# A four-layer graph network on one core: attention of all batches as one stream of head pairs, with the hops of the batch before and the first two layers of the batch behind it as its filler

**Trace summary.** The page is one execution under the profiler, slowest core; times in us unless marked ns, Lnnn a source line. Parts: engine busy times, 40 slices in busy tenths (PEclk is TensorE's granted clock), DMA queues, the critical chain, the costliest instruction groups (busy, mean ns, idle before and its releaser), DMA issues. The chain is left out here.

```text
span 2150.4 us, 40616 instructions
## 1 busy us (share of the span) xinstructions
PE 1627.0 (76%) x16627; PEld 1188.3 (55%) x16627; DVE 1335.9 (62%) x2895; ACT 1282.1 (60%) x1817; POOL 144.3 (7%) x168
## 2 busy tenths in 40 slices
PE   3575678797788868787788878778787977878655
PEld 2432565386545765466554774457653765447545
DVE  2244557667676666656676667666586676766633
ACT  2223677646783477826786377836776367836950
POOL 0000000001000100001000010001000010002001
PEclk8688689998999989998999989998899989999778
DMA  3100200103000120002001020002001030000100
GB/s 99 49 1 20 80 30 21 40 2 109 21 29 23 52 68 21 32 9 99 21 21 40 11 99 30 21 21 89 31 21 40 2 109 21 30 1 21 50 1 11
DMA packets 32416, 80.25 MB, mean 37 GB/s; under 512 B 4938, under 2 KB 14696, under 8 KB 32104
## 3 DMA queue, kind: packets, MB, share of 16 engines
q1 hardware_dynamic: 31080, 73.45, 9.9%
q0 software_dynamic: 1152, 4.19, 0.6%
HBM read 73.44 MB, written 4.19 MB: 36 GB/s over the span
## 5 line engine op out<-in xcount | busy, mean ns | idle before, releaser
L797 PE MATMUL QB<-ident,work 128*128 128x128 f32 x2048 | 312.7, 307 | 72.9 <-ACT work L1007 68.8
L1007 ACT ACTIVATE work<-work,ebias 128x1024 f32<-128x1024 f32 x256 | 293.6, 1147 | 76.4 <-DVE ebias L1328 75.5
L797 PEld LDWEIGHTS QB<-ident,work 128*128 128x128 f32 x2048 | 274.9, 161 | 111.4 <-ACT work L1007 83.9
L1310 DVE CUSTOM_DVE_ANT_0 work<-escore,sr 128x1024 f32<-128x1024 f32 x256 | 307.8, 1221 | 29.2 <-issue 13.0
L999 ACT ACTIVATE work<-work,sl 128x1024 f32<-128x1024 f32 x256 | 285.7, 1144 | 26.6 <-DVE zmax L1310 26.6
L871 ACT ACTIVATE work<-QB 128x1024 f32<-128x1024 f32 x256 | 259.7, 1015 | 7.4 <-DVE x L1413 4.5
L580 PE MATMUL R<-work,t_hi 128*128 128x128 f16 x2048 | 179.1, 222 | 5.3 <-DVE work L1096 5.1
L580 PE MATMUL R<-work,t_lo 128*128 128x128 f16 x1024 | 177.2, 222 | 0.0
L580 PEld LDWEIGHTS R<-work,t_hi 128*128 128x128 f16 x2048 | 161.6, 100 | 9.4 <-issue 3.7
L644 PE MATMUL QA<-ident,side 128*128 128x128 f32 x512 | 101.9, 364 | 85.3 <-DMA side<-in_adj 47.7
L1096 DVE TENSOR_TENSOR side<-side 128x512 f16<-128x512 f32 (+1 forms) x144 | 107.8, 749 | 91.3 <-ACT side L871 90.8
(11 more groups left out here) (207 smaller groups left out, 3609.4 us busy)
## 6 DMA issues: line engine op xcount, KB each, us to landing
side<-in_adj SPq DMA_DIRECT2D x64, 512.0 KB, 3.4
escore<-in_adj SPq DMA_DIRECT2D x64, 512.0 KB, 3.2
x<-in_x SPq DMA_DIRECT2D x8, 512.0 KB, 4.7
out<-x POOLq DMA_DIRECT2D x8, 512.0 KB, 4.6
work<-in_L_gnn_conv_w SPq DMA_DIRECT2D x1, 1088.0 KB
work<-in_L_gnn_w_ih SPq DMA_DIRECT2D x1, 384.0 KB
work<-in_L_gnn_w_hh SPq DMA_DIRECT2D x1, 192.0 KB
escore<-in_L_gnn_w_se SPq DMA_DIRECT2D x9, 1.5 KB
```

The source lines that it names most:

```text
L797: last = pe.transpose(q[:, col(j)], zbuf[:, h, col(j)], ident[:, :])
L1007: act.activation(zbuf[:, h, :], zbuf[:, h, :], ACT.Exp, bias=ebias[:, t, h:h + 1], scale=1.0, accum_out=rsum[:, t, h:h + 1])\
L1310: dve.tensor_tensor_reduce(out=zbuf[:, h, :], in0=e, in1=sr[:, h, :], scale=1.0, scalar=-3e38, op0=add, op1=mx, accum_out=zmax[:, t, h:h + ...
```

**Old kernel.**

- time, median of 3 runs (lowest to highest): 2149.53 us (2148.92 to 2152.52)
- the profiled execution's own time: 2152.23 us
- its span in the profile, mean granted TensorE clock: 2150.4 us, 0.887
- TensorE busy: 1627.0 us (76%)
- VectorE busy: 1335.9 us (62%)
- ScalarE busy: 1282.1 us (60%)

**Reference program.**

```python
# _L0: relu(x @ W[:d] + (A @ x) @ W[d:] + bias)
def _L1_gnn_ref(x, mask, w_se, ...):
    h = relu(bn(conv1d(xc, conv1_w, 0)))
    h = bn(conv1d(h, conv2_w, 8))
    x_conv = relu(h + xc).T
    s = x @ w_se.T + b_se
    dist = sq[:, :, None] + sq[:, None, :] - 2.0 * einsum('bnd,bmd->bnm', s, s)
    x_nmp = einsum('bnm,bmd->bnd', exp(-dist) * mask, relu(x @ w_msg.T + b_msg))
    # GRU cell of [x_conv, x_nmp] with state x: r, z, nn_
    return (1.0 - z) * nn_ + z * x
def _L2_gnn_ref(node_features, adjacency, W_proj, a_w, bias):
    scores = s_left[:, :, None, :] + s_right[:, None, :, :] + adjacency[..., None] * we
    scores = leaky_relu(scores, 0.2) + (NEG * (adjacency <= 1e-05))[..., None]
    agg = einsum('bijh,bjhd->bihd', softmax(scores, axis=2), h)
    return leaky_relu(node_features + agg + bias, 0.5)
def _L3_gnn_ref(h, adj, W, conv_w, conv_b):
    out = conv_w[0] * (curr := h @ W.T)
    for k in range(1, 4):
        curr = adj / row_sum @ curr
        out = out + conv_w[k] * curr
    return leaky_relu(out + conv_b[0], 0.2)
x = _layernorm(x + _L0(x, adj)); x = _layernorm(x + _L1(x, adj))    # "first layers"
x = _layernorm(x + _L2(x, adj)); x = _layernorm(x + _L3(x, adj))    # attention, hops
```

**Patch.** The cycles go. The attention of all batches becomes one stream of 128 head pairs, cut in quarters (`quarter`), and the filler is one list of steps with weights, by which the quarters are spread over it (`plan`). Beside the attention of batch b run now, in this order: the projection of b and the first products of batch b+1, the hops of batch b-1, the adjacency and first layers of batch b+1 through gates, norm and score vectors (`before_attention`, `handing_over`). The attention's product with its values comes one pair later than before. To keep all this apart, the PSUM banks get other tenants (QB only the attention's transposes, and R0 only its products; three half banks in turn the filler's), waits for a free bank are listed one by one (`FREE`), the gates are done in two halves, a hop starts on the first half of its vector, the adjacency has four buffers instead of two, the next x is loaded early a second time, and several SBUF buffers share space with others.

```diff
     }
     WHERE = {use: (key, j) for key, uses in USES.items() for j, use in enumerate(uses)}
+    THREE = ("QA0", "QA1", "R1")
+    BANK = {"h2": "QA", "first": "QA", "conv": "QA", "side": "R1", "dist": "R1", "mask": "QA1",
+            "nmp": "QA0", "turn1": "QA", "sl": "R1", "sr": "QA", "att": "R0",
+            "x3T": "QA", "h3": "QA"}
+    BANK |= {f"hop{k}_{g}": THREE[(2 * k + g) % 3] for k in range(3) for g in range(2)}
+    BANK |= {f"adj{j}": THREE[j % 3] for j in range(2 * T)}
+    BANK |= {f"l0_{c}": THREE[(2 * T + c) % 3] for c in range(4)}
+    BANK |= {use: ("R1", "QA1", "QA0")[j % 3] for j, use in enumerate(USES["gates"])}
+    BANK |= {f"pT{i}": f"QB{i % 2}" for i in range(T * H)}
...
-        gate_t, hid, cand = work[:, 0:2, :], work[:, 2, :], work[:, 3, :]
-
...
 
+        gate_t, cand, hid = side[:, 0:2, :], side[:, 2, :], side[:, 3, :]
...
-        h3, vk, wh = by_tile(work[:, 6, :]), by_tile(work[:, 7, :]), work[:, 8, :]
-        vk_hl = [work[:, i, :].bitcast(f16).rearrange("p (k t d) -> p k t d", k=2, t=T) for i in (9,)]
-        vk_hl.append(side[:, 2, :].bitcast(f16).rearrange("p (k t d) -> p k t d", k=2, t=T))
+        ADJ_SLOT = (0, 1, 3, 2)
+        x_early = by_tile(side[:, 1, :])
+        h3, vk, wh = by_tile(xT[:, :]), by_tile(fa[:, :]), xc[:, :]
+        vk2 = side[:, 2, :].bitcast(f16).rearrange("p (k t d) -> p k t d", k=2, t=T)
+        vk_hl = [(by_tile(c_hi[:, inner]), by_tile(c_lo[:, inner])), (vk2[:, 0, :, :], vk2[:, 1, :, :])]
...
+        FREE = {"h2": [("sr_made", 0, H)], "x0T": [("h2_made", -1, 1)], "y": [("x0T_lo", 0, 1)],
+                "x3T": [("y_lo_made", 2, 1), ("h2_made", 1, 1), ("hop_read", -1, 6)],
+                "h3": [("x3T_lo", 0, 1)],
+                "hop0_0": [("h3_made", 0, 1), ("vk_lo_made", 0, 1)],
+                "hop0_1": [("h3_made", 0, 1), ("vk_lo_made", 0, 1)],
+                "hop1_0": [("sl_made", 1, 1), ("hop_read", -1, 6)],
+                "hop1_1": [("hop_read", 0, 1)], "hop2_0": [("hop_read", 0, 2)],
+                "hop2_1": [("hop_read", 0, 3)],
+                "adj0": [("y_lo_made", 0, 1), ("hop_read", -2, 4)],
+                "adj1": [("y_lo_made", 0, 1), ("hop_read", -2, 5)],
+                "adj2": [("sl_made", -1, 1), ("hop_read", -2, 6)],
...
-        SLOW = {"x0T": 1, "x1T": 1, "aggregate_in": 1, "aggregate": 2, "conv1": 1, "conv2": 2}
+        SHIFT = {"project": (1, 1), "x0T": (1, 1), "aggregate_in": (1, 1), "adjacency": (0, 1),
+                 "aggregate": (0, 1), "norm0_b": (0, 0), "x1T": (1, 1), "conv1": (1, 1), "s_rows": (1, 1),
+                 "s_sum": (0, 1), "s_parts": (0, 0), "s_sides": (0, 0), "conv2": (0, 1), "conv2_b": (0, 1),
+                 "message_in": (0, 1), "message_in_b": (0, 1), "unit": (0, 1), "unit_halves": (0, 1),
+                 "received": (1, 1), "gate_h": (1, 1), "gate_r": (1, 1), "gate_n": (1, 1), "gate_z": (1, 1),
+                 "norm1": (1, 2), "x2T": (1, 1), "left": (1, 1), "s_right": (1, 1), "x3T": (1, 1),
...
-                both("", "norm2")
-                both("", "norm2_b")
-                both("gates")
-                if b is not None and a is not None:
-                    step("after_first", a, pa)
-                both("", "x3T")
-                both("gates_b", "h3")
-                both("gates_c")
-                both("candidate", "hop", 0, 0)
-                both("norm1")
-                both("norm1_b", "hop", 0, 1)
-                both("x2T", "hop", 1, 0)
-                both("project")
-                both("", "hop", 1, 1)
-                both("s_right")
-                start_attention("scores", 0)
-                start_attention("probs", 0)
-                start_attention("scores", 1)
-                both("", "hop", 2, 0)
-                start_attention("probs", 1)
-                both("", "hop", 2, 1)
-                both("", "finish")
...
+            def before_attention(b, then):
+
+                a, c = b + 1, b - 1
+                if a < B:
+                    then(("fetch", a, 0), ("fetch_x", a), w=5 if 0 <= b else 0)
+                elif b < B:
+                    then(w=5)
+                else:
+                    then(w=12)
+                if 0 <= b < B:
+                    then(("project", b))
+                if a < B:
+                    then(("x0T", a), w=2)
+                    then(("aggregate_in", a), ("fetch", a, 1))
+                if 0 <= c:
+                    then(("norm2", c))
+                    then()
+                    then(("norm2_b", c))
+                    then(w=0.5)
+                    then(("x3T", c))
+                    then()
+                    then(("h3", c))
+                    then()
+                    for k in range(3):
+                        if k == 1 and a < B:
+                            then(("fetch", a, 2), w=0)
+                        then(("hop_a", c, k), w=1.5)
+                        then(("hop_b", c, k, 0), ("hop", c, k, 0), w=1)
+                        then(("hop_b", c, k, 1), ("hop", c, k, 1), w=1)
+                    if a >= B:
+                        then()
+                        then(("finish", c))
+                        then(("finish_b", c))
+                if a >= B:
+                    return
                 for t in range(T):
+                    if t == 0:
+                        if c < 0:
+                            then(("fetch", a, 2))
+                        then(("fetch", a, 3))
+                    if t < 4:
+                        then(("adjacency", a, t), ("fetch", a, t + 4), w=0.6)
+                    else:
+                        then(("adjacency", a, t), w=0.6)
+                    if t == 1 and 0 <= c:
+                        then(("finish", c), w=0)
+                    if t == 3 and 0 <= c:
+                        then(("finish_b", c), w=0)
+                then(w=0.5)
+                for g in range(4):
+                    then(("aggregate", a, g))
+                then(w=0.5)
+                then(("norm0", a), w=2)
+                then(("norm0_b", a))
+                then(("x1T", a))
+                then()
+                then(("conv1", a))
+                then(("s_rows", a, 0), w=0.5)
+                then(("s_rows", a, 1), w=0.5)
+                for j in range(CONV_CHUNKS):
+                    extra = {1: [("s_sum", a, 0)], 2: [("s_sum", a, 1)], 3: [("s_parts", a, 0)],
+                             4: [("s_parts", a, 1)], 5: [("message_in", a, 0)],
+                             6: [("s_sides", a, 0)], 7: [("message_in", a, 1)], 8: [("s_sides", a, 1)],
+                             9: [("message_in_b", a)]}.get(j, [])
+                    then(("conv2", a, j), *extra, w=0.6)
+                then(w=0.5)
+                then(("conv2_b", a), w=0.5)
+                n = 16 + 3
+                units = [[] for _ in range(n)]
                 for u in range(UNITS):
+                    units[u].append(("unit", a, u))
+                    units[u + 1].append(("unit_halves", a, u))
+                    units[u + 3].insert(0, ("message", a, u))
                     if u % T == T - 1:
+                        units[u + 3].insert(1, ("received", a, u // T))
+                for u in units:
+                    then(*u, w=0.4)
+                then(("gate_h", a, 0), ("gate_h", a, 1), w=0.5)
+                for name in ("gate_r", "gate_n", "gate_z"):
+                    for i in range(2):
+                        then((name, a, i), *([("cand", a, i)] if name == "gate_z" else []), w=0.6)
+                then(("candidate", a, 0), w=0.5)
+                then(("candidate", a, 1), w=0.5)
+                then(("norm1", a))
+                then(w=1)
+                then(w=1)
+                then(("norm1_b", a))
+                then(("x2T", a))
+                then()
+
+            def handing_over(a, then):
+
+                then(("left", a), w=0)
+                for h in range(H):
+                    then(("s_right", a, h), w=0.5)
+
+            def plan():
+
+
+                parts, quarters = [], []
+                for b in range(-1, B + 1):
+                    weights = []
+
+                    def then(*steps, w=1.0):
+                        parts.append(list(steps))
+                        weights.append(w)
+
+                    before_attention(b, then)
+                    body = len(weights)
+                    if b + 1 < B:
+                        handing_over(b + 1, then)
+                    if not 0 <= b < B:
+                        quarters += [12 if b == B and j == 0 else 0 for j in range(len(weights))]
+                        continue
+                    body_quarters = 8 * T - 2 if b + 1 < B else 8 * T
+                    body_weight, done, so_far = sum(weights[:body]), 0, 0.0
+                    for j, w in enumerate(weights):
+                        so_far += w
+                        upto = min(8 * T, round(body_quarters * so_far / body_weight)) if j < body \
```

(212 more changed lines are left out.)

706 lines of the change are left out of this document (298 added, 408 removed), and 10 rows, old and new, of the table FREE.

**Predicted.** TensorE was taken to set each round once attention filled its waits, 192 / 0.9 = 214 us. First layers 231 + 7 x 214 + last attention 120 + last hops 95 = 1944 us; predicted 1945 us, range 1870 to 2075 us.

**Outcome.** The edit cost 9.3% of the run time.

The kernel takes 2348.5 us in place of 2150.3 us: it is slower, ratio 1.0925, 95% interval 1.0903 to 1.0948. The prediction was faster, 1945 us.

A forecast was written before the change was run, and what follows sets the result against it.

The forecast's parts named there:

- the attention would close the waits: In each round, attention spread over the whole round leaves TensorE 90% busy: 192 / 0.9 = 214 us instead of 247.
- The first layers of batch 0: At the kernel's start, before the first score, these still stand alone and take 231 us.
- The rival: Hops, first layers and gates in single file; attention closes half the waits: round 261 us, kernel 2273 us; slower 0.16.
- The argument against this rival: In the filler, halves of gates and hops and four adjacency buffers shorten waits, and attention has work in every quarter; no size.
- No work is removed: Over the whole kernel, the change removes nearly no work; a round keeps 192 us of TensorE work.
- the last attention beside hops: At the kernel's end, the last attention, now beside the hops of batch 6, takes about 120 us.
- the hops of batch 7: Behind the last attention, these hops still stand alone and take about 95 us.

**Why the prediction was wrong.**

The change was forecast to gain 205 us, to 1945 us with a range to 2075, and lost 198 (2348.5 us).

**What failed: that the attention would close the waits, so that TensorE is 90% busy.** The prediction took a round (one batch's attention with its filler) to be 192 us of TensorE work plus waits, and held that attention spread over the whole round would close most of the waits, so that the round falls from 247 us to 192 / 0.9 = 214 us. It took 283 us, with TensorE busy 207 of them, 73%. A round is not set by the busiest engine here. With the attention shortened to an eighth of its keys and the order unchanged, the round of the kernel after still took 241 us, with TensorE busy 170 of them. That is near the length of the filler's chain, in which a step waits for the engine ahead of it: with no attention beside them, first layers and gates took 161 us and the hops some 73.

**The main cause: hops and gates, which stood beside each other, stand in single file.** In the kernel before, the hops of one batch and the gates, norm and score vectors of the next were laid step by step beside each other, two independent chains that filled each other's waits in 68 us, with TensorE busy 59 of them. In the new order the filler is one list: hops, then first layers, then gates. The same steps with the adjacency and the first products of x took 109 us a round before and 150 after (with more of the attention among them), while the other stages took 137 and 133. To test the order apart, the kernel before was changed in this one point, all hops ahead of the gates in the stage that has next to no attention: a round went from 247 to 288 us and the kernel from 2156 to 2442 us. So the single file by itself costs 41 us a round in the old kernel, more than the 36 us by which the rounds of the two kernels differ. The kernel after points the same way: its first round, which has no hops, took 224 us, and the rounds with hops 283, so there the hops add 59 us; before, hops and gates together took 68.

**What is given back, and what the attention adds.** With both kernels' attention shortened, the new round is 17 us longer than the old one (241 and 224 us), not 41. So the other parts of the change (gates in halves, hops started on half their vector, four adjacency buffers, another order of the first products) shorten the chain by the remainder, some 24 us, an estimate from those two numbers that no run isolates. The first layers of batch 0 agree with it: with no attention and no hops beside them they took 192.5 us before (38.5 to 231.0) and 161.0 after (38.5 to 199.5). By VectorE's lines 11 of these 31.5 us come ahead of the first norm, and 10 in the gates, which took 26 us from the last split of the messages to the second norm before and 16 after. The other 19 of the 36 us a round are the attention's: it adds 42 us to the shortened round in the new order and 24 in the old.

**Why the attention did not fill the waits.** In this program every engine goes through its own fixed order. In the first norm of a round TensorE stood 9.05 us for the normalised x, and VectorE 11.01 us for the split of its transpose, while the attention's next score, whose buffer was free by 1121.8 us, stood behind it in VectorE's order until 1137.85 us. The Trainium skill says the same of the queues (PSUM — Partial Sum Buffer, section "Engine vs sequencer instructions": ScalarE, VectorE and GpSimd are strict FIFO, and matmuls start and complete in program order); this trace agrees for VectorE, by those 11.01 us. Two other spreads of the attention did not help: about twice as much of it in the norms and transposes made the kernel 2431 us, and none beside hops and gates 2428 us, both 294 us a round. In the latter, hops and gates lost 14 us and the other stages gained 25. That an attention step that fills a wait also delays the filler's next step would explain this growth; no run isolates it.

**The rival was the right mechanism with too small a price.** The prediction named the single file as the strongest way to the other side, with 261 us a round and 2273 us, and gave slower 0.16. Its 261 us were 192 us of TensorE's work and 69 of waits, half of the 97 and 41 us for which TensorE idled in first layers and hops alone. Measured were 207 and 76 us. So the larger part of what it lacked is TensorE's own time: 195 us in the round of before that was read by stages, 207 in that of after, with 2083 matmuls in both and a granted clock of 0.78 to 0.90 in the stages after, 0.75 to 0.97 before. That 69 came near 76 is partly luck, as 30 of the 97 us were idle time of the start-up, before the first layers began at 38.5 us. The argument against this rival, that halves and buffers shorten the waits, was true (some 24 us by the estimate above), but that is less than what the single file takes (41 us).

**Smaller terms.** No work is removed: right, 16627 matmuls in both. The first layers of batch 0 were taken as 231 us and took 199.5; the last attention beside hops as 120 and took 133; the hops of batch 7 as 95 and took 89. The last attention has only hops beside it; it took 33 us longer than the 100 us that it took alone before.

**What stays open.** It is open why the attention adds 42 us to a round in the new order (283 against 241) and 24 in the old one (247 against 224). In the old one the stage of adjacency and first products took 41.3 us with the attention and 40.5 with a short one, so it let the attention in for almost nothing; why the new order has no such place was not isolated. It is not only where the attention stands: with none beside hops and gates, nearly as in the old kernel, it still added 53 us (294 against 241). The other tenants of the PSUM banks, with three half banks for the filler, and the product with the values one pair later change the attention too, and neither was tested by itself. Hops beside gates in the new order were not tried: hops use there the buffers of the first layers (`fa`, `xT`, `xc`, `c_hi`) and the half of `t_hi` and `t_lo` that the next batch's adjacency is to fill.

**What to carry to other kernels.**

Where no engine is busy all the time (here 76, 62 and 60% before), ask how long a round stays when the data of its costliest stage are shrunk and the order is kept: here 241 of 283 us stayed, which showed that a chain of steps and not an engine's load set the round. Here two chains that do not depend on each other were worth more side by side than each of them beside the attention, which shares their queues: before laying one under another, look at which pairing is given up. Where each engine has a fixed order, work that is spread into waits may also stand ahead of what is being waited for; measure a second spread before trusting the first.

**What the runs showed of the hardware.**

In the stretches named here the granted clock of TensorE was lower where TensorE waited more (not in every stretch: in the adjacency after it was 0.90, busy 12.3 of 22.5 us). In the kernel after, in the norm ahead of the hops and the products behind it, TensorE was busy 11.3 of 23 us at a mean granted clock of 0.62; in the hops right behind, 38.0 of 38 us, at 1.00, the 2.4 GHz level. In the kernel before, gates beside hops ran at 0.97, with TensorE busy 59 of 68 us; the same steps in single file at 0.76, with it busy 70 of 110 us.

```profile
1017.00:1040.00 23.00, 11.30 (x122) 10.04 (x121) 13.24 (x38) 10.46 (x12) 2.66 (x2) 0.62 0.00 1
1040.00:1078.00 38.00, 38.00 (x676) 37.46 (x674) 20.95 (x53) 19.61 (x27) 0.00 (x0) 1.00 0.13 44
```

Over the whole kernel the mean clock fell from 0.887 to 0.846, and the same matmuls were busy 45 us longer (1671.9 and 1627.0 us). As an estimate from these two sums, TensorE's slower work cost at most some 45 of the 198 us, and that only if all of it lay on the path.
